# Query-key product as four 64x64 matmuls, and a reciprocal root by logarithm and exponential, in a self-attention kernel with weights by domain

### What is the reference?

```python
# x: (16384, 50, 64), H = 2 heads of HD = 32
idx = domain_ids - 1
q = einsum('bfe,beo->bfo', x, W_Query_domains[idx]).reshape(b, f, H, HD)
k = einsum('bfe,eo->bfo', x, W_key).reshape(b, f, H, HD)
v = einsum('bfe,eo->bfo', x, W_Value).reshape(b, f, H, HD)
scores = einsum('bihd,bjhd->bhij', q, k) / sqrt(HD)
attn = softmax(scores, axis=-1)
out = einsum('bhij,bjhd->bihd', attn, v).reshape(b, f, e)
out = relu(out + einsum('bfe,eo->bfo', x, W_Res))
mean, var = mean and variance of out over its last axis
out = (out - mean) * rsqrt(var + EPS) * ln_scale[idx] + ln_bias[idx]
```

### What was edited?

T becomes four products of 64x64 per chunk: row half r (the sample) times column half e, each with 250 columns, in the order (0,0), (1,1), (0,1), (1,0), into a tensor of two PSUM banks, one for each row half. The weight's block-diagonal copy falls away, so that `a_tab` and its load per chunk are half as large. The off-diagonal products need x with its sample halves swapped: `xsw`. The loads of `xbd` and `xsw` are made for two chunks (once for one) at a time, the first group of an iteration ahead, in the step u = 4 of the one before it; T now waits for them. T moves behind the attention-value product in TensorE's order. The transposes of x come in three lumps (4, 3 and 3 fields), all in u = 3, in one bank where there were two. The clamp that writes `yt` moves from VectorE to ScalarE (`Relu`). The reciprocal root is now exp(-0.5 ln v) on ScalarE, in u = 2, with one activation table set asked for at the start, and one Newton step of four small GpSimd operations, in u = 3; VectorE forms -v/2 for it in one more operation. The multiplication by `rstd` of sample half 0 moves from u = 3 to u = 4.

```diff
-XT_LUMPS = [(0, 5), (5, 5)]
+XT_LUMPS = [(0, 4), (4, 3), (7, 3)]
+X_LOADS = [(0, 2), (2, 4), (4, 5)]
+X_LOAD_OF = [0, 0, 1, 1, 2]
...
-        a_tab = sb("a_tab", [P, D, H, 2, E])
+        a_tab = sb("a_tab", [P, D, H, E])
...
+        xsw = sb("xsw", [P, U, PC, F])
-        a_sb = sb("a_sb", [P, U, H, 2, E])
+        a_sb = sb("a_sb", [P, U, H, E])
...
+            def load_x(t, g):
+                lo, hi = X_LOADS[g]
+                p0 = chunk(t, lo) % (U * ITS * 2) * PC
+                for s in range(2):
+                    mine, other = slice(s * E, (s + 1) * E), slice((1 - s) * E, (2 - s) * E)
+                    px = bass.ds(p0, (hi - lo) * PC)
+                    sp.dma_start(xbd[mine, lo:hi, :, s, :].rearrange("p u q j -> p (u q) j"), xt[mine, px, :]
+                                 ).then_inc(xb_in[g], 16)
+                    sp.dma_start(xsw[mine, lo:hi, :, :].rearrange("p u q j -> p (u q) j"), xt[other, px, :]
+                                 ).then_inc(xb_in[g], 16)
...
-                        if u == 0 and "xt_on" in on:
-                            sp.wait_ge(S["xt_ev"], t * 2)
-                        ge(sp, S["s_mm"], c - 4)
-                        ge(sp, S["v_mm"], c - 4)
-                        for s in range(2):
-                            r = slice(s * E, (s + 1) * E)
-                            sp.dma_start(xbd[r, u, :, s, :], xt[r, pairs(c), :]).then_inc(xbd_in[u], 16)
+                    if "front" in on and u == 1:
+                        ge(sp, S["v_mm"], (t - 5) * U - 1)
+                        load_x(t, 1)
+                    if "front" in on and u == 2:
+                        ge(sp, S["v_mm"], (t - 5) * U)
+                        load_x(t, 2)
...
+                    if "ahead" in on and u == 4:
+                        if "front" in on:
+                            sp.wait_ge(S["v_mm"], (t - 5) * U + 2)
+                        if "xt_on" in on:
+                            sp.wait_ge(S["xt_ev"], (t + 1) * 3)
+                        load_x(t + 1, 0)
...
-                        pool.wait_ge(S["lvar_done"], k + 1)
-                        ge(pool, S["n_done"], k * 2)
-                        for s in range(2):
-                            r = slice(s * FI, (s + 1) * FI)
-                            nc.gpsimd.tensor_tensor(rstd[0:NP, r], lvar[0:NP, r],
-                                                    mhalf[0:NP, :].to_broadcast([NP, FI]), ALU.pow
-                                                    ).then_inc(S["rstd_done"], 1)
...
+                    if u == 3 and "ln" in on:
+                        k = t - 12
+                        v, y, r = lhalf[0:NP, :], rs0[0:NP, :], rstd[0:NP, :]
+                        a, b, c = nw1[0:NP, :], nw2[0:NP, :], nw3[0:NP, :]
+                        pool.wait_ge(S["lhalf_done"], k + 1)
+                        pool.wait_ge(S["rs0_done"], k + 1)
+                        nc.gpsimd.tensor_tensor(a, v, y, ALU.mult).then_inc(S["nw_done"], 1)
+                        pool.wait_ge(S["nw_done"], k * 3 + 1)
+                        nc.gpsimd.tensor_tensor(b, a, y, ALU.mult).then_inc(S["nw_done"], 1)
+                        pool.wait_ge(S["nw_done"], k * 3 + 2)
+                        nc.gpsimd.tensor_tensor(c, b, three2[0:NP, :].to_broadcast([NP, 2 * FI]), ALU.add).then_inc(S["nw_done"], 1)
+                        pool.wait_ge(S["nw_done"], k * 3 + 3)
+                        ge(pool, S["n_done"], k * 2)
+                        nc.gpsimd.tensor_tensor(r, y, c, ALU.mult).then_inc(S["rstd_done"], 1)
...
-                    if lagged(on, u, 4):
-
-                        c = chunk(t, u, 4)
-                        dve.wait_ge(S["av_mm"], c + 1)
-                        if u == 4 and "y_full" in on:
-                            dve.wait_ge(S["y_in"], (t - 10) // ITS * (ITS * 16))
-                        nc.vector.tensor_scalar(yt[:, :, pairs(c)], ps_y[:, 0:HW_].rearrange("p (q f) -> p f q", q=PC),
-                                                0.0, None, ALU.max).then_inc(S["y_ev"], 1)
...
-                    if u == 3 and "ln" in on:
+                    if u == 4 and "ln" in on:
                         scaled(k, 0)
...
+                        nc.vector.tensor_scalar(lhalf[0:NP, :], lsq[0:NP, :], -0.5 * E * E, -0.5 * EPS * E * E,
+                                                ALU.mult, ALU.add).then_inc(S["lhalf_done"], 1)
...
+            nc.scalar.preload_act_table_set("natural_log_exp_and_others")
...
+                    if lagged(on, u, 4):
+
+                        c = chunk(t, u, 4)
+                        act.wait_ge(S["av_mm"], c + 1)
+                        if u == 4 and "y_full" in on:
+                            act.wait_ge(S["y_in"], (t - 10) // ITS * (ITS * 16))
+                        nc.scalar.activation(yt[:, :, pairs(c)], ps_y[:, 0:HW_].rearrange("p (q f) -> p f q", q=PC),
+                                             ACT.Relu).then_inc(S["y_ev"], 1)
...
+                    if "xt" in on and u == 3:
+                        x_out(t, 0, on)
+                        x_out(t, 1, on)
...
+                    if "ln" in on and u == 2:
+                        k = t - 12
+                        act.wait_ge(S["lvar_done"], k + 1)
+                        ge(act, S["rs0_done"], k)
+                        nc.scalar.activation(lln[0:NP, :], lvar[0:NP, :], ACT.Ln).then_inc(S["ln_done"], 1)
+                        act.wait_ge(S["ln_done"], k + 1)
+                        ge(act, S["rstd_done"], k)
+                        nc.scalar.activation(rs0[0:NP, :], lln[0:NP, :], ACT.Exp, scale=-0.5
+                                             ).then_inc(S["rs0_done"], 1)
...
+                    if "xt" in on and u == 3:
+                        x_out(t, 2, on)
...
                         pe.wait_ge(a_in[u], (t - 4) * 16)
+                        pe.wait_ge(xb_in[X_LOAD_OF[u]], (t - 4) * 64)
                         ge(pe, S["t_ev"], c)
-                        for h in range(H):
-                            last = nc.tensor.matmul(ps_t[:, h * HW_:(h + 1) * HW_],
-                                                    a_sb[:, u, h, :, :].rearrange("p s e -> p (s e)"),
-                                                    xt[:, pairs(c), :].rearrange("p q f -> p (q f)"),
-                                                    start=True, stop=True)
-                        last.then_inc(S["t_mm"], 1)
                     if lagged(on, u, 4):
...
+                    if "front" in on:
+
+                        for r, e in ((0, 0), (1, 1), (0, 1), (1, 0)):
+                            k = slice(r * E, (r + 1) * E)
+                            xs = xbd[k, u, :, e, :] if r == e else xsw[k, u, :, :]
+                            last = nc.tensor.matmul(ps_t2[e * E:(e + 1) * E, r, 0:HW_], a_sb[k, u, r ^ e, :], xs,
+                                                    start=True, stop=True)
+                        last.then_inc(S["t_mm"], 1)
```

More of the change, by code:

```diff
@@ L104, in sem @@
             return ctx.enter_context(nc.semaphore(name))
-        ps_t, ps_s, ps_pt, ps_v, ps_y, ps_bk = (
+        ps_s, ps_pt, ps_v, ps_y, ps_bk, ps_xt = (
             ctx.enter_context(nc.psum_tensor(n, [P, 512], F32))
-            for n in ("ps_t", "ps_s", "ps_pt", "ps_v", "ps_y", "ps_bk"))
-        ps_xt = ctx.enter_context(nc.psum_tensor("ps_xt", [P, 2, 512], F32))
-        a_banks = [(ps_xt[:, 0, :], ps_xt[:, 1, :]), (ps_y, ps_bk)]
+            for n in ("ps_s", "ps_pt", "ps_v", "ps_y", "ps_bk", "ps_xt"))
+        ps_t2 = ctx.enter_context(nc.psum_tensor("ps_t2", [P, 2, 512], F32))
+        ps_t = ps_t2[:, 0, :]
+        a_banks = [(ps_t2[:, 1, :], ps_xt), (ps_y, ps_bk)]
         ident = sb("ident", [P, P])
@@ L116, in build @@
         wv = sb("wv", [P, E])
-        a_tab = sb("a_tab", [P, D, H, 2, E])
+        a_tab = sb("a_tab", [P, D, H, E])
         wres = sb("wres", [P, P])
         vmask = sb("vmask", [P, 2])
-        mhalf = sb("mhalf", [P, 1])
+        three2 = sb("three2", [P, 1])
         idx_tab = sb("idx_tab", [P, NI * 2], I32)
@@ L145, in build @@
         lvar = sb("lvar", [P, 2 * FI])
+        lhalf = sb("lhalf", [P, 2 * FI])
+        lln = sb("lln", [P, 2 * FI])
+        rs0 = sb("rs0", [P, 2 * FI])
+        nw1 = sb("nw1", [P, 2 * FI])
+        nw2 = sb("nw2", [P, 2 * FI])
+        nw3 = sb("nw3", [P, 2 * FI])
         rstd = sb("rstd", [P, 2 * FI])
@@ L200, in build @@
             xc_done max_done sub_done sum_done rc_done y_ev
-            lsum_done c_done lsq_done lvar_done n_done e_norm rstd_done x_idx_done o_idx_done g_idx_done pool_go
+            lsum_done c_done lsq_done lvar_done lhalf_done ln_done rs0_done nw_done n_done e_norm rstd_done x_idx_done o_idx_done g_idx_done pool_go
             gam_done o_done""".split()
@@ L204, in build @@
         a_in = [sem(f"a_in{b}") for b in range(U)]
-        xbd_in = [sem(f"xbd_in{b}") for b in range(U)]
+        xb_in = [sem(f"xb_in{g}") for g in range(len(X_LOADS))]
```

(88 more changed lines are left out.)

7 lines of the change are left out of this document (3 added, 4 removed).

### What did one profiled run look like?

How to read it: one execution, slowest core, us unless ns; L and a number is a source line. 1 busy time by engine, 2 the same in 40 slices (tenths; PEclk the granted TensorE clock), 3 DMA queues, 4 the chain that set the end, 5 groups by cost and what they waited for, 6 DMA issues and landing times.

```text
span 8649.3 us, 285142 instructions
## 1 busy us (share of the span) xinstructions
PE 8207.7 (95%) x91083; PEld 7232.0 (84%) x91083; DVE 6844.8 (79%) x12202; ACT 5432.7 (63%) x9935; POOL 6995.5 (81%) x6288
## 2 busy tenths in 40 slices
PE   6999999999999999999999999999999999999994
PEld 5888888888888888888888888888888888888883
DVE  6688888888878888788888887878888888888885
ACT  2666666666666666666666666666666666666662
POOL 1588888888888888888888888888888888888886
PEclk8999999999999999999999999999999999999996
DMA  2444444444444444444444444444444444444442
GB/s 47 109 130 129 130 129 128 130 129 130 132 126 132 126 132 129 129 129 129 129 129 130 129 132 127 132 126 133 127 131 129 130 129 129 129 128 130 128 120 67
DMA packets 1899855, 1080.88 MB, mean 125 GB/s; under 512 B 1600560, under 2 KB 1811896, under 8 KB 1899827
## 3 DMA queue, kind: packets, MB, share of 16 engines
q1 hardware_dynamic: 1783667, 639.34, 28.9%
q0 software_dynamic: 116160, 441.18, 17.7%
HBM read 238.21 MB, written 216.28 MB: 53 GB/s over the span
## 4 chain that ended last, share of the span: by engine, by line
POOL 36%; issue 27%; DVE 21%; PE 10%; DVEq 3%; POOLq 2%; DMA 1%; ACT 0%; SPq 0%; ACTq 0%
POOL rstd L386 14%; POOL n_sb L333 6%; DVE n_sb L524 5%; DVE mx L558 5%; POOL o_sb L337 5%; POOL out_y L362 5%; DVE lsum L503 5%; POOL gb_sb L378 4%; PE ps_s L748 4%; PE ps_bk L739 3%; DVE sm L535 2%; DVE c_sb L507 2%; DVEq L524 1%; POOL g_idx L370 1%; DVEq L83 1%
## 5 line engine op out<-in xcount | busy, mean ns | idle before, releaser
L350 POOL TENSOR_TENSOR e_sb<-e_sb,sm 100x500 f32<-100x500 f32 x1650 | 1683.8, 1020 | 756.0 <-DVE sm L538 755.9
L646 ACT ACTIVATE e_sb<-e_sb 100x500 f32<-100x500 f32 x1650 | 1023.2, 620 | 1456.7 <-DVE e_sb L563 1456.6
L706 PE MATMUL ps_t<-xt,a_sb 128*128 (+1 forms) x6600 | 1694.3, 379 | 191.2 <-DMA a_sb<-a_tab 190.3
L748 PE MATMUL ps_s<-xbd,t_sb 128*100 128x100 f32 x16500 | 1783.7, 256 | 0.0
L765 PE MATMUL ps_v<-wv,xbd 128*100 128x64 f32 x16500 | 1682.7, 249 | 0.0
L642 ACT ACTIVATE pt_sb<-ps_pt 100x500 f32<-100x500 f32 x1650 | 969.0, 587 | 1095.1 <-PE ps_pt L758 808.3
L748 PEld LDWEIGHTS ps_s<-xbd,t_sb 128*100 128x100 f32 x16500 | 1610.3, 168 | 37.6
L706 PEld LDWEIGHTS ps_t<-xt,a_sb 128*128 128x128 f32 x6600 | 1229.4, 190 | 436.9 <-issue 304.9
L765 PEld LDWEIGHTS ps_v<-wv,xbd 128*100 128x100 f32 x16500 | 1591.2, 168 | 0.0
L717 PEld LDWEIGHTS ps_y<-pt_sb,vbd 100*64 100x64 f32 x33000 | 1096.6, 137 | 531.4 <-issue 530.7
L650 ACT ACTIVATE vbd<-ps_v,vmask 100x320 f32<-100x320 f32 x3300 | 1532.5, 515 | 2.0 <-PE ps_v L765 2.0
(11 more groups left out here) (99 smaller groups left out, 9738.8 us busy)
## 6 DMA issues: line engine op xcount, KB each, us to landing
a_sb<-a_tab SPq DMA_DIRECT2D x1650, 128.0 KB, 2.1
xbd<-xt SPq DMA_DIRECT2D x3300, 62.5 KB, 2.2
yst<-yt SPq DMA_DIRECT2D x330, 625.0 KB, 4.0
xin<-in_x,x_idx POOLq DMA_INDIRECT x660, 4.1
out_y<-o_sb,o_idx POOLq DMA_INDIRECT x660
gb_sb<-gb_scratch,g_idx POOLq DMA_INDIRECT x330, 3.7
xt<-in_w_q SPq DMA_DIRECT2D x1, 128.0 KB, 3.0
g_tab<-gdom_scratch SPq DMA_DIRECT2D x5, 6.4 KB
```

What stands on the lines that cost most here:

```text
L350: nc.gpsimd.tensor_tensor(v, v, r, ALU.mult).then_inc(S["e_norm"], 1)
L706: last = nc.tensor.matmul(ps_t[:, h * HW_:(h + 1) * HW_], a_sb[:, u, h, :, :].rearrange("p s e -> p (s e)"), xt[:, pairs(c), :].rearrange( ...
L748: last = nc.tensor.matmul(ps_s[0:TOK, q * TOK:(q + 1) * TOK], t_sb[:, BUF3[b], q, :, :].rearrange("p h i -> p (h i)"), xbd[:, b, q, :, :]. ...
```

### How fast was the old version?

| | before |
|---|---|
| median of 3 runs | 8633.13 us |
| profiled execution, its own time | 8651.08 us |
| its span | 8649.3 us |
| TensorE busy (PE) | 8207.7 us, 95% |
| VectorE busy (DVE) | 6844.8 us, 79% |
| ScalarE busy (ACT) | 5432.7 us, 63% |
| GpSimd busy (POOL) | 6995.5 us, 81% |
| DMA queue of SyncE, share of 16 engines | 28.9% |
| DMA queue of GpSimd, share of 16 engines | 17.7% |
| mean granted clock | 0.986 |

### What happened to the run time?

New time over old: 1.137, so slower.

The kernel after takes 9820.03 us (median of 4 runs, 9818.9 to 9820.91), where the kernel before took 8636.66 us beside it: a ratio of 1.137, with a 95% interval of 1.135 to 1.1389. It is slower by 1183 us, where about 640 us less were forecast.

What follows compares the result with a forecast made beforehand. The prediction took TensorE, busy for 95% of the span, to bound the main loop. Its terms summed as 8633 - 660 + 165 - 190 - 100 + 150 = 7998, so about 8000 us, with a range of 7740 to 8520 us.

Steps and rivals of the forecast that it cites:

- a T that takes half as long: T in the main loop: four products side by side take 0.4 us less per step, 660 us over 1650 steps.
- a wait for weights that goes: T's wait for weights: the halved weight load and x loaded ahead can remove 190 us.
- a root that no longer holds VectorE: Root on GpSimd: most of VectorE's 503 us wait goes, but only some 100 us lie on TensorE's path.
- 150 us charged for a fuller ScalarE: Cost added for ScalarE's little slack and for the first x load having to land within one step: 150 us together.
- steps of 4.7 us in the forecast: Step length set against ScalarE's busy time, which was to go from 3.3 to about 4.0 us per step.
- 0.1 us given back: A drain of TensorE between product shapes may cost back 0.1 us per step, 165 us.
- The forecast's way to the other side: Four products run one after another: T takes about 1.8 us, 0.85 us more per step; kernel about 9400 us.

Runs made afterwards that it cites:

- the exact wait: Kernel after, with SyncE's wait before the next iteration's first x load binding only where a block of 125 pairs begins, every fifth iteration: 8445.93 us, ratio 0.9781.

### Why was the prediction wrong?

The forecast was 8000 us, from a T that takes half as long, a wait for weights that goes, a root that no longer holds VectorE, and 150 us charged for a fuller ScalarE and for x loads that must land within a step. The kernel took 9820 us, 1183 us more than before.

**The main cause.** The four x loads for the next iteration's first chunks could be issued only when the last lump of the x transposes had left ScalarE, early in step u = 4, because SyncE waited in every iteration for all three lumps. From there to the first product of the next iteration it took 7.3 us in the iteration shown: 0.25 us to the first issue, 2.1 us to the fourth, 4.4 us until that one landed, together with the weights, and 0.6 us more to the product. TensorE had 3.7 us of work left. It idled 3.8 us in 325 of 330 iterations, 1244 us in all, and then ran part of the next step at half its clock: 322 stretches, 1766 us. That step took 5.7 us in about half of the iterations and 7.0 us in the others, where it takes 4.2 us in an iteration without the wait. With only that wait changed, so that it binds in one iteration of five, the idle waits fell to 67, the half-clock stretches to 65, and the kernel took 8446 us, 1374 us less. Nothing else in the kernel was touched, so the wait, with the clock it cost, is what made the change slow.

**The step that failed** is the sentence "the first x load must land within one step; I charge 150 us for both". It names the right place, but the load that counts is the last of the four, with the weights behind it, and the time was not worked out. In place of the 150 us, four fifths of this wait alone cost 1374 us. The trace of the kernel before had the terms (start us, us; a group's KB and us to landing; waits in us, times, longest us):

```profile
4341.18 0.77 ACT L635 ACTIVATE xt<-ps_xt 128x625 f32 x1
4342.13 1.38 SPq L269 DMA_DIRECT2D xbd<-xt  x2
4343.74 1.01 PE L706 MATMUL ps_t<-xt,a_sb 128*128 x4
...
4345.64 0.52 SPq L259 DMA_DIRECT2D a_sb<-a_tab  x1
...
4348.85 1.11 PE L706 MATMUL ps_t<-xt,a_sb 128*128 x4 [0.57 <-DMA a_sb<-a_tab]
...
a_sb<-a_tab SPq DMA_DIRECT2D x1650, 128.0 KB, 2.1
xbd<-xt SPq DMA_DIRECT2D x3300, 62.5 KB, 2.2
...
SPq L269 <- ACT xt L635: 2633.4, 326, 32.4
```

The last lump left ScalarE at 4341.95, and the first x issue came 0.2 us later. Two x issues took 1.38 us of SyncE's queue, so four take 2.8 us; the weight load came about 1 us behind such a pair, and landed after 2.1 us. That is an estimate of 6.1 us from the last lump to the weights, against steps of 4.7 us in the forecast, and the x loads alone, at the 2.2 us of one of half the size, need 4.5 us.

The same wait for the lumps stood in SyncE's queue before the change (2633 us in all), and it already cost TensorE something, but little. The first T of an iteration had its weights, issued ahead of the wait, and read x directly. The weights of the second T stood behind the waiting x loads and the load of `yst`, and this T waited some 0.6 us for them in every iteration looked at. These are the 312 waits, 190 us in all, that the forecast expected to go with the smaller load. The change made T, at the head of the iteration, a reader of the copies and put its weights behind them too, and the 190 us became 1244 us.

**The clock was not in the sum.** The forecast had neither an idle time nor a clock that falls after it. An iteration with the wait took 29.5 us and one without it 23.8 us in the same kernel, so an idle time of 3.8 us cost 5.7 us. The two whole kernels give nearly the same: 1375 us of span over 257 fewer half-clock stretches, 5.3 us each, in spite of a new gap of 0.7 us in most iterations of the quicker one.

**The order of the two kinds of load was not the cause.** Issuing the weights ahead of the x loads saved 41 us only, since the last x load lands at the same moment as the weights did (4931.1 and 4931.3 us in one iteration).

**ScalarE's share was small.** With the clamp back on VectorE the kernel took 9748 us, 72 us less. The clamp takes 0.40 us, and the logarithm and exponential 0.21 and 0.22 us, with 0.03 us between them and 0.14 us before the next exponential. The Trainium skill, "ScalarE: Activation LUTs", section "Table sets: the hidden batching unit", says that one set holds both functions; the trace agrees, as 0.24 us from the logarithm's start to the exponential's leave no room for a reload.

**T itself gained near its forecast, the loop around it less.** The forecast was 0.4 us less per step and 0.1 us given back. An undisturbed step went from 4.38 to 4.12 us, 0.26 us less, and T's stretch from 0.94 to 0.58 us. The four products did run side by side: their eight passes of 250 columns took 0.58 us to the next group, where four such passes of full width took 0.94 us before. The Trainium skill, "TensorEngine Tiling (Array Packing)", section "Key Properties", says that a change of tiling mode drains TensorE. The trace agrees in part: the weight loads paused 0.32 us before the attention-value product, before the change too, and now also 0.37 us behind T, but only 0.06 us between the attention-value product and T, where the shape changes as well.

**What the half with T was worth.** The kernel before with the new root alone took 8421 us, and the whole change with the exact wait 8446 us. So the products and the loads cost 25 us net beside the root, and the 2.2% by which that kernel beats the one before are the root's. The gain is there where no wait binds: such an iteration takes 23.8 us, with the root alone an iteration takes 24.7 us, and before the change 25.3 us (means between 2000 and 4000 us). But every fifth iteration still has the wait and takes 29.5 us: the four others gain 0.9 us each on the root alone, and it loses 4.8 us, more than they gain. Without the root, the products and the loads with the exact wait took 8869 us, 2.65% more than before.

**The root was under-sized.** The forecast gave it 100 us. Alone on the kernel before it gave 215 us (8421 us). In the kernel after it was worth 574 us (10394 us without it), and with the exact wait 423 us (8869 us without it). In that last kernel the power on GpSimd holds VectorE for 2 us in each iteration, and TensorE then waits 353 us in all for the evictions behind it. In the kernel after, the waits for the loads rose from 1244 us to 1367 us without the root. So the gains of the two halves do not add.

**A sum that does not come out.** The forecast's way to the other side, four products one after another, was priced at near 9600 us; 0.85 us more in each of 1650 steps is 1403 us, so it should have read 10036 us, less the waits saved. The measured 9820 us is not far from that by chance only: the products did run side by side.

**What stays open.** How fast the kernel is with no such wait at all was not tried; a fifth of it is a true dependency of this order, where a block of pairs ends. The gap of 0.7 us at u = 2 in the kernel with the exact wait, 178 us in 253 times, has no cause that the trace names. No run moved the gathers away from the four x loads.

### What carries over to other kernels?

When a change lets the first operation of an iteration read something that was copied late in the one before, write down the path from the last producer to that operation, with issue and landing of each load in the queue, and set it against the work that the bound engine has left; the mean shares of the profile's page say nothing about it. A wait that is already there once per iteration, as the 312 waits for weights were here, says where that path runs. Put into a wait only what the transfer reads: a counter that is right but a whole iteration too strict cost 1374 us here. Price a repeated idle time of TensorE with the clock behind it. And measure each half of a change alone: here the root's gain hid that the half with T gave nothing, even with the exact wait.

### What was not expected of the hardware?

- An idle time of 3.8 us on average on TensorE brought the granted clock from 1.00 to 0.50 in nearly every iteration (321 stretches of 5.1 us on average in the loop), while repeated gaps of 0.7 us left it at 1.00.
- Loads of 125 KB within SBUF, four issued right behind each other, took 4.3 to 4.5 us to land where GpSimd's gathers took 46.6% of the DMA engines at the same time, and 2.8 to 3.0 us where they took none. Loads of half the size took 2.2 us (median, kernel before). With a load of 625 KB issued 1.7 us behind the slow four they took 4.4 to 4.7 us.
- Four 64x64 products of 250 columns took 0.58 us until the next group began, a pause of the weight loads of 0.37 us included.
